# An eight-core vision-tower kernel: in the first attention all products of query and key with decay powers go to VectorE, none to Pool

## The chip, the cores and the metric
The kernel is one program that runs on the 8 cores of one Trainium2 chip, each on its part of the tokens. The metric is device time in microseconds of the slowest core; lower is better. Each core has TensorE (matrix products into PSUM), VectorE, ScalarE, Pool (GpSimd) and SyncE, which here issues the transfers.

## The reference, cut to what matters
A vision tower of four layers, each an attention and a feed-forward part with residuals, after a patch embedding. The first attention is a linear one with a decay per head and channel:

```python
Q = (xn @ WQ.T + bQ).reshape(batch, seq_len, N_HEADS, D_HEAD)   # K, V alike
gate = jax.nn.silu(xn @ Wg.T + bg).reshape(batch, seq_len, N_HEADS, D_HEAD)
alpha = jax.nn.sigmoid(alpha_logit)
def step(h, qkv):
    q, k, v = qkv
    h = alpha[None, :, :, None] * h + k[:, :, :, None] * v[:, :, None, :]
    o = jnp.einsum('bhi,bhij->bhj', q, h)
    return (h, o)
...
y = (o * gate).reshape(batch, seq_len, D_INNER) @ WO.T + bO
return residual + y
```

So the output of token t is the sum over earlier tokens s of (sum over channels of q_t k_s alpha^(t-s)) v_s. There are 16 heads of 64 channels, worked on as 8 pairs of heads (128 partitions), and 257 tokens.

## The kernel before, in words
Each engine has its own instruction order, written out by hand; semaphores tie the engines together. The first attention runs over the 8 pairs n = 0 to 7.

**TensorE** (`a0_pe`): `project(n)` computes query and key, feature-major, into PSUM banks 0 and 1 (12 matmuls at line 272), then the values, token-major, into bank 7 (lines 388 and 390), then the gate's projection into bank 2 (6 matmuls, line 272). `scores(n)` builds the causal score matrix from blocks of several sizes at line 410: 16-wide blocks from q16 with kA and kB, 32-wide from q32 and k32, 64-wide from q64 and k64, 128-wide from q128 and k128, and a last one of a single query column taken from `q0` itself. `mix(n)` (lines 436 to 441) multiplies masked scores with values, `output(n)` (line 449) applies the output weights. The order in the loop is mix(n), scores(n+1), output(n), project(n+2). Ahead of the loop stand project(0), five clock-keeping matmuls (written as `keep_clock(pe, 5)`, line 189), scores(0), project(1).

**ScalarE** (`a0_act`): for each pair it copies query and key with their biases from PSUM to SBUF (`q0`, line 519, and `k0`, line 520, 257 columns each), computes the gate (line 522) and rounds the weights of pair n+2 (line 499).

**VectorE** (`a0_dve`): `prep(n)` forms q16, q32, kB, kA and k32 as (PSUM + bias) x power with `scalar_tensor_tensor` (the helper `powered`, line 566), and `lastp`, a product of one column of `q0` and `k0` (line 575). `tokens(n)` adds the values' bias (lines 581, 582). `gate(n)` is lines 593 to 598, `split(n+2)` line 532, `mask(n+1)` line 588, `add(n)` line 603. In the loop the order is gate(n), split(n+2), mask(n+1), (from n = 4 a piece of the next feed-forward's weights, line 792), add(n), prep(n+2), tokens(n+2).

**Pool** (`a0_pool`): clears two tiles and then forms q64, q128, k64 and k128 for each pair from the SBUF copies `q0` and `k0` with `tensor_tensor` (lines 634 to 638).

`scores(n)` waits for both: `a0_prep`, which VectorE raises after k32, and `a0_prepg`, which Pool raises after k128. The next `project` waits for `a0_prep` too. SyncE loads the weights into a ring of 8 slots, freed by the output matmuls.

Of the kernel before, what the change touches and what calls it, by code (L numbers as in the profile page):

```python
# [10 lines left out]
P = 128  # L11
# [4 lines left out]
N = 257  # L16
# [15 lines left out]
HP = 8  # L32
# [65 lines left out]
def build(nc, dram, out):  # L98
# [3 lines left out]
    ALU = mybir.AluOpType  # L102
    ACT = mybir.ActivationFunctionType
    AX = mybir.AxisListType
    ctx = ExitStack()
    with ctx:
# [5 lines left out]
        def sem(name):  # L112
            if name not in sems:
                assert len(sems) < 157, sorted(sems)
                sems[name] = ctx.enter_context(nc.semaphore(name))
            return sems[name]
# [35 lines left out]
        ps = ctx.enter_context(nc.psum_tensor("ps", [P, 8, BANK], f32))  # L152
# [5 lines left out]
        def vec(name):  # L158
            a, b = VECS[name]
            return vecs[:, a:b]  # L160
# [6 lines left out]
        def over(row, n):  # L167
            return row.unsqueeze(1).broadcast_to([row.shape[0], n, row.shape[1]])

        def raw(what, which=0):  # L170
            k = PLACE[what, which]
            return ring[:, k % RING, 0:LOADS[k][2]]

        def loaded(eng, what, which=0):

            k = PLACE[what, which]
            eng.wait_ge(sem(f"ring{k % RING}"), 16 * (k // RING + 1))
# [77 lines left out]
        def ready_table(act, func):  # L255
            act.activation(epsc[:, 4:5], epsc[:, 0:1], func)
# [88 lines left out]
        powt, powr = ar.take("powt", HP, NEXP), ar.take("powr", HP, NEXP)  # L345
        lga = ar.take("lga", 4, HP)
        q0, k0, g0 = ([ar.take(f"{x}{i}", N) for i in range(2)] for x in ("q0", "k0", "g0"))
        q16, kA, kB = ar.take("q16", 16, 16), ar.take("kA", 8, 16), ar.take("kB", 8, 32)
        q32, k32 = ar.take("q32", 4, 32), ar.take("k32", 4, 32)
        q64, k64 = ar.take("q64", 2, 64), ar.take("k64", 2, 64)  # L350
        q128, k128 = ar.take("q128", P + 1), ar.take("k128", 2, P)
# [5 lines left out]
        E0 = -EMIN  # L357

        def R(e):
            return EMAX - e  # L360

        def a0_pe(pe):
# [38 lines left out]

            def scores(n):
                pe.wait_ge(sem("a0_prep"), n + 1)
                pe.wait_ge(sem("a0_prepg"), n + 1)

                def block(r0, r1, c0, lhs, rhs):
                    for h in range(2):
                        rows = slice(64 * h, 64 * h + 64)
                        x = rhs[rows]
                        yield pe.matmul(ps[r0:r1, 4 + h, c0:c0 + x.shape[1]], lhs[rows], x, start=True, stop=True)  # L410

                def blocks(*args):
                    for _ in block(*args):
                        pass

                for i in range(2):
                    cb = i * SC0
                    for m in range(4):
                        g = 4 * i + m
                        blocks(32 * m, 32 * m + 16, cb + 32 * m, kA[:, g, :], q16[:, 2 * g, :])  # L420
                        blocks(32 * m, 32 * m + 32, cb + 32 * m + 16, kB[:, g, :], q16[:, 2 * g + 1, :])
                    for m in range(2):
                        g = 2 * i + m
                        blocks(64 * m, 64 * m + 32, cb + 64 * m + 32, k32[:, g, :], q32[:, g, :])
                    blocks(0, 64, cb + 64, k64[:, i, :], q64[:, i, :])
                blocks(0, P, P, k128[:, 0, :], q128)
                for mm in block(0, P, SC0 + P, k128[:, 1, :], q0[n % 2][:, 2 * P:N]):
                    mm.then_inc(sem("pair_s"), 1)
# [47 lines left out]
        def powers(act, pairs):  # L476
            for m in pairs:
                act.activation(powt[:, m, :], vec("expo"), ACT.Exp, scale=lga[:, 3, m:m + 1])
                act.activation(powr[:, m, :], vec("expo_r"), ACT.Exp, scale=lga[:, 3, m:m + 1]).then_inc(sem("a0_pow"), 1)
# [14 lines left out]
        def a0_act(act):  # L494
            def split(n):
                loaded(act, "a0", n)
                if n >= 2:
                    act.wait_ge(sem("a0_proj"), 2 * n - 2)
                act.copy(wh[n % 2], raw("a0", n)[:, 0:3 * C * P]).then_inc(sem("pair_wh"), 1)

            split(0)
            split(1)
            powers(act, range(1, 2))
            n0.act(act, lambda: powers(act, range(2, 3)))
            for i, c in n0.parts:
                act.activation(rs0[:, 0, c], ps[:, 2 + i, 0:c.stop - c.start], ACT.Ln, bias=epsc[:, 0:1]).then_inc(sem("a0_log"), 1)
            for i, c in n0.parts:
                act.wait_ge(*n0.done(i))
                for k in range(C):
                    ins = act.activation(xs[0][:, k, c], XN[:, k, c], ACT.Identity, bias=vec("ln_beta")[:, k:k + 1])  # L510
                ins.then_inc(sem("pair_xh"), 1)
            for i, c in n0.parts:
                act.wait_ge(sem("a0_log"), i + 1)
                act.activation(rs0[:, 1, c], rs0[:, 0, c], ACT.Exp, scale=-0.5).then_inc(sem("a0_rstd"), 1)
            powers(act, range(3, HP))
            for n in range(HP):
                w = raw("a0", n)
                act.wait_ge(sem("a0_proj"), 2 * n + 1)
                act.activation(q0[n % 2], ps[:, 0, 0:N], ACT.Identity, bias=w[:, 1280:1281]).then_inc(sem("a0_q"), 1)
                act.activation(k0[n % 2], ps[:, 1, 0:N], ACT.Identity, bias=w[:, 1281:1282]).then_inc(sem("pair_qk"), 1)  # L520
                act.wait_ge(sem("a0_proj"), 2 * n + 2)
                act.activation(g0[n % 2], ps[:, 2, 0:N], ACT.Silu, bias=w[:, 1283:1284]).then_inc(sem("a0_vg"), 1)
                if n + 2 < HP:
                    split(n + 2)
                if n >= 4:
                    f0.high_up(act, 0, n - 4)
            ready_table(act, ACT.Ln)

        def a0_dve(dve):
# [27 lines left out]
            def prep(n):  # L557
                up, down = powt[:, n, :], powr[:, n, :]
                q, k = q0[n % 2], k0[n % 2]
                bq, bk = (raw("a0", n)[:, 1280 + x:1281 + x] for x in range(2))  # L560

                def view(bank, w):
                    return ps[:, bank, 0:2 * P].rearrange("p (a b) -> p a b", b=w)

                def powered(to, x, bias, power):
                    return dve.scalar_tensor_tensor(to, x, bias, power, ALU.add, ALU.mult)

                dve.wait_ge(sem("a0_pow"), n + 1)
                dve.wait_ge(sem("a0_q"), n + 1)
                powered(q16, view(0, 16), bq, over(up[:, E0 - 8:E0 + 8], 16))  # L570
                powered(q32, view(0, 64)[:, :, 32:64], bq, over(up[:, E0:E0 + 32], 4))
                dve.wait_ge(sem("pair_qk"), n + 1)
                powered(kB, view(1, 32), bk, over(down[:, R(24):R(24) + 32], 8))
                powered(kA, view(1, 32)[:, :, 0:16], bk, over(down[:, R(8):R(8) + 16], 8))
                dve.tensor_tensor(lastp[:, n % 2:n % 2 + 1], q[:, N - 1:N], k[:, N - 1:N], ALU.mult)
                powered(k32, view(1, 64)[:, :, 0:32], bk, over(down[:, R(32):R(32) + 32], 4)).then_inc(sem("a0_prep"), 1)

            def tokens(n):
                w = raw("a0", n)
# [46 lines left out]
        def a0_pool(pool):  # L626
            for h in range(2):
                pool.memset(at0[h], 0.0).then_inc(sem("a0_zero"), 1)
            for n in range(HP):
                up, down = powt[:, n, :], powr[:, n, :]  # L630
                pool.wait_ge(sem("a0_pow"), n + 1)
                pool.wait_ge(sem("a0_q"), n + 1)
                q, k = q0[n % 2], k0[n % 2]
                pool.tensor_tensor(q64, q[:, 0:2 * P].rearrange("p (a b) -> p a b", b=P)[:, :, 64:P], over(up[:, E0:E0 + 64], 2), ALU.mult)
                pool.tensor_tensor(q128, q[:, P:N], up[:, E0:E0 + P + 1], ALU.mult)
                pool.wait_ge(sem("pair_qk"), n + 1)
                pool.tensor_tensor(k64, k[:, 0:2 * P].rearrange("p (a b) -> p a b", b=P)[:, :, 0:64], over(down[:, R(64):R(64) + 64], 2), ALU.mult)
                pool.tensor_tensor(k128, k[:, 0:2 * P].rearrange("p (a b) -> p a b", b=P), over(down[:, R(P):R(P) + P], 2), ALU.mult)\
                    .then_inc(sem("a0_prepg"), 1)

        h_a0 = (sem("pair_added"), HP + 1)


# [1599 lines left out]
```

## Time and profile before

| | |
|---|---|
| time, median of 3 runs | 646.86 us (646.69 to 663.68) |
| the profiled execution's own time | 647.76 us |
| its span, slowest core (core 1) | 646.2 us (cores: 635.5 to 646.2) |
| busy: PE, VectorE, ScalarE, Pool | 598.6, 413.3, 311.1, 91.0 us |
| chain that ended last | PE 74%, VectorE 9%, issue 8%, ScalarE 7% |

The first attention lies between about 27 and 94 us. The page gives each engine's busy time and the chain of work that ended last; the timelines give single instructions, where "x2" merges two alike and the durations of neighbours can overlap a little, so that the cost of one in a run is the distance between two starts. In the chain each piece runs up to the start of the next.

### The profile page before, as it was taken

The numbers are of one execution on the slowest core, as the hardware profiler recorded it, in microseconds if no ns is written. First come the engines' busy times: TensorE is split into PE (matmuls) and PEld (weight loads), VectorE is DVE, ScalarE is ACT, GpSimd is POOL, SyncE is SP. The second block draws the span as 40 slices with busy tenths as digits, with TensorE's granted clock in tenths as the row PEclk, the third lists the DMA queues.
The fourth block names the chain that finished last, engine by engine and source line by source line (L and its number), as shares of the span: only waits on it lengthen the run. The fifth ranks groups of instructions, "written<-read, shape, count | busy, mean of one in ns | idle before, by whom it ended". The sixth has DMA issues, their size and how long they took to land.

```text
span 646.2 us, 15673 instructions; the slowest of 8 cores (635.5 to 646.2 us)
## 1 busy us (share of the span) xinstructions
PE 598.6 (93%) x5277; PEld 553.3 (86%) x5277; DVE 413.3 (64%) x1007; ACT 311.1 (48%) x744; POOL 91.0 (14%) x122
## 2 busy tenths in 40 slices
PE   8799998989999999899997999999989899979997
PEld 7799788989999888799996764799988888869997
DVE  1677666986885577678876364489976268961101
ACT  2823226633644345457654235377653566624331
POOL 0122210013352000000000100000100065640100
PEclk9999899999999999999897999999996989999999
DMA  8713342198323046536531231028941100110950
GB/s 239 252 67 132 133 140 122 13 309 302 149 75 112 2 131 197 182 145 252 208 149 65 77 120 66 1 69 271 392 168 67 57 10 2 65 40 28 329 227 9
DMA packets 14283, 86.83 MB, mean 134 GB/s; under 512 B 1596, under 2 KB 2302, under 8 KB 6014
## 3 DMA queue, kind: packets, MB, share of 16 engines
q1 hardware_dynamic: 14206, 85.83, 38.0%
q8 instruction: 45, 0.74, 0.5%
q14 instruction: 32, 0.26, 0.1%
HBM read 85.62 MB, written 0.20 MB: 133 GB/s over the span
## 4 chain that ended last, share of the span: by engine, by line
PE 74%; DVE 9%; issue 8%; ACT 7%; DVEq 0%; ACTq 0%; POOL 0%; POOLq 0%
PE ps L272 34%; PE ps L749 4%; PE ps L1138 4%; PE ps L189 3%; PE ps L410 3%; PE ps L1823 2%; DVE hb L1970 2%; PE ps L449 1%; PE ps L1490 1%; PE ps L1312 1%; PE ps L1288 1%; PE ps L1278 1%; PE ps L388 1%; PE ps L1545 1%; PE ps L279 1%
## 5 line engine op out<-in xcount | busy, mean ns | idle before, releaser
L189 PE MATMUL ps<-mean_sb 128*128 128x128 f32 x346 | 47.4, 285 | 4.1 <-DVE HT L1415 1.6
L189 PEld LDWEIGHTS ps<-mean_sb 128*128 128x128 f32 x346 | 43.7, 199 | 7.1 <-issue 7.0
L1970 DVE TENSOR_TENSOR_SCAN hb<-dA,h,ps 128x256 f32<-128x256 f32 x64 | 42.4, 723 | 7.4 <-PE ps L1833 5.0
L1161 ACT ACTIVATE f0raw<-ps 128x516 f32<-128x516 f32 x36 | 21.9, 609 | 42.5 <-PE ps L272 40.5
L1241 POOL TENSOR_TENSOR HT<-HT,f0scaled 128x516 f32<-128x516 f32 x8 | 27.0, 3373 | 95.7 <-DVE f0scaled L1195 95.5
L1166 ACT ACTIVATE f3hid<-ps,vecs 128x130 f32<-128x130 f32 x64 | 20.2, 366 | 33.2 <-PE ps L749 33.2
L1823 PE MATMUL ps<-dg,dt 128*128 128x256 f32 x128 | 34.1, 389 | 0.9 <-DVE hb L1970 0.9
L1193 DVE SCALAR_TENSOR_TENSOR f3scaled<-ps,vecs,f3rows 128x130 f32<-128x130 f32 x16 | 4.9, 347 | 43.9 <-PE ps L1138 36.1
L1903 ACT ACTIVATE dA<-d,a3c 128x256 f32<-128x256 f32 x64 | 28.3, 500 | 8.1 <-DVE hb L1970 7.5
L749 PE MATMUL ps<-XN,ring 128*128 128x130 f32 x256 | 30.0, 275 | 0.7 <-DVE XN L240 0.7
L225 ACT ACTIVATE SQ<-XC 128x258 f32<-128x258 f32 (+1 forms) x17 | 7.1, 420 | 47.7 <-DVE XC L248 47.6
L1138 PE MATMUL ps<-f3hid,ring 128*128 128x130 f32 x256 | 30.0, 274 | 0.0
L749 PEld LDWEIGHTS ps<-XN,ring 128*128 128x128 f32 x256 | 29.2, 190 | 0.8 <-issue 0.8
L1138 PEld LDWEIGHTS ps<-f3hid,ring 128*128 128x128 f32 x256 | 29.3, 190 | 0.0
L1823 PEld LDWEIGHTS ps<-dg,dt 128*128 128x128 f32 x128 | 22.4, 194 | 4.0 <-issue 1.6
L272 PE MATMUL ps<-f0hid0hi,f0wd0hi 128*128 128x258 f32 x80 | 23.5, 294 | 2.1 <-DVE f0scaled L1195 2.1
L272 PE MATMUL ps<-f0hid0hi,f0wd0lo 128*128 128x258 f32 x80 | 23.3, 291 | 0.0
L272 PE MATMUL ps<-f0hid0lo,f0wd0hi 128*128 128x258 f32 x80 | 23.3, 291 | 0.0
L272 PE MATMUL ps<-xshi,f0wu0hi 128*128 128x258 f32 x76 | 21.7, 286 | 1.1 <-ACT f0raw L1161 1.1
L1344 ACT ACTIVATE at<-ps,nmax 128x257 f32<-128x257 f32 (+1 forms) x32 | 13.1, 422 | 19.8 <-DVE nmax L1394 19.8
L1699 POOL MEMSET vt<- 128x512 f32 x1 | 0.5, 524 | 153.7 <-DVE HT L1059 153.7
L1046 DVE SCALAR_TENSOR_TENSOR f1prod<-ps,vecs,f1sig 128x258 f32<-128x258 f32 x32 | 15.4, 481 | 9.4 <-ACT f1sig L1006 9.3
(749 smaller groups left out, 2097.9 us busy)
## 6 DMA issues: line engine op xcount, KB each, us to landing
ring<-in_w_f_up SPq DMA_DIRECT2D x33, 1024.0 KB, 5.9
ring<-in_w_f_dn SPq DMA_DIRECT2D x25, 1024.0 KB, 8.0
ring<-in_w_a SPq DMA_DIRECT2D x8, 706.0 KB, 16.9
ring<-in_w_a SPq DMA_DIRECT2D x8, 577.5 KB, 4.2
f2rowsb<-f_rows SPq DMA_DIRECT2D x1, 2193.0 KB, 17.6
f2rowsa<-f_rows SPq DMA_DIRECT2D x1, 1548.0 KB, 11.6
f1rowsb<-f_rows SPq DMA_DIRECT2D x1, 1032.0 KB, 10.5
ring<-in_w_a SPq DMA_DIRECT2D x1, 1024.0 KB, 4.9
```

The costliest lines, as they stand in the source:

```text
L189: pe.matmul(ps[:, bank, 0:P], x, x, start=True, stop=True)
L272: mm = pe.matmul(out, w[i], x[j], start=(first and n == 0), stop=(last and n == 2))
L410: yield pe.matmul(ps[r0:r1, 4 + h, c0:c0 + x.shape[1]], lhs[rows], x, start=True, stop=True)
L749: mm = pe.matmul(self.bank(u * f.groups + g, i), raw("f3_up", u)[:, col:col + P], XN[:, k, 0:w], start=(k == 0), stop=(k == C - 1))
L1046: ins = dve.scalar_tensor_tensor(q, x, vec("f1_b3")[:, s * f.mt + g:s * f.mt + g + 1], self.sig[G % 2], ALU.add, ALU.mult)
L1138: mm = pe.matmul(out, raw("f3_dn", u)[:, col:col + P], self.hid[u % 2][0][:, m, :], start=first, stop=last)
L1161: act.activation(self.raw[G % 3], self.bank_pair(G), ACT.Silu).then_inc(self.sem("sig"), 1)
L1166: ins = act.activation(self.hid[u % 2][0][:, m, :], self.bank(G, i), ACT.Relu, bias=vec("f3_b1")[:, u * f.mt + m:u * f.mt + m + 1])
L1241: pool.tensor_tensor(self.h[:, :, 0:w], self.h[:, :, 0:w], self.scaled[u % 2], ALU.add).then_inc(self.sem("added"), 1)
L1823: mm = pe.matmul(state_in(q)[:, :, t * P:(t + 1) * P], dt3[ct % 2][:, t, :], dg3[:, t, 2 * j:2 * j + 2, :], start=True, stop=True)
L1903: e = act.activation(dA3[q % DA][:, i, :], d3[:, ct, 1:N], ACT.Exp, scale=a3c[:, col:col + 1])
L1970: ins = dve.tensor_tensor_scan(hb3[q % HB][:, i, :], dA3[q % DA][:, i, :], state_in(q)[:, i, :], h03[:, ct, n:n + 1], ALU.mult, ALU.add)
```

## The change
VectorE's `prep` now forms all nine products, the four larger ones in the same manner as the five it had: from PSUM, with the bias, times the power. `a0_prep` is raised after the last of them, k128. TensorE's wait for Pool is gone, and Pool only clears its two tiles. ScalarE copies one column of query and key, the last, which `lastp` and the last score block read.

```diff
             def scores(n):
                 pe.wait_ge(sem("a0_prep"), n + 1)
-                pe.wait_ge(sem("a0_prepg"), n + 1)
...
-                act.activation(q0[n % 2], ps[:, 0, 0:N], ACT.Identity, bias=w[:, 1280:1281]).then_inc(sem("a0_q"), 1)
-                act.activation(k0[n % 2], ps[:, 1, 0:N], ACT.Identity, bias=w[:, 1281:1282]).then_inc(sem("pair_qk"), 1)
+                act.activation(q0[n % 2][:, N - 1:N], ps[:, 0, N - 1:N], ACT.Identity, bias=w[:, 1280:1281]).then_inc(sem("a0_q"), 1)
+                act.activation(k0[n % 2][:, N - 1:N], ps[:, 1, N - 1:N], ACT.Identity, bias=w[:, 1281:1282]).then_inc(sem("pair_qk"), 1)
...
                 powered(q16, view(0, 16), bq, over(up[:, E0 - 8:E0 + 8], 16))
                 powered(q32, view(0, 64)[:, :, 32:64], bq, over(up[:, E0:E0 + 32], 4))
+                powered(q64, view(0, P)[:, :, 64:P], bq, over(up[:, E0:E0 + 64], 2))
+                powered(q128, ps[:, 0, P:N], bq, up[:, E0:E0 + P + 1])
                 dve.wait_ge(sem("pair_qk"), n + 1)
                 powered(kB, view(1, 32), bk, over(down[:, R(24):R(24) + 32], 8))
                 powered(kA, view(1, 32)[:, :, 0:16], bk, over(down[:, R(8):R(8) + 16], 8))
                 dve.tensor_tensor(lastp[:, n % 2:n % 2 + 1], q[:, N - 1:N], k[:, N - 1:N], ALU.mult)
-                powered(k32, view(1, 64)[:, :, 0:32], bk, over(down[:, R(32):R(32) + 32], 4)).then_inc(sem("a0_prep"), 1)
+                powered(k32, view(1, 64)[:, :, 0:32], bk, over(down[:, R(32):R(32) + 32], 4))
+                powered(k64, view(1, P)[:, :, 0:64], bk, over(down[:, R(64):R(64) + 64], 2))
+                powered(k128, view(1, P), bk, over(down[:, R(P):R(P) + P], 2)).then_inc(sem("a0_prep"), 1)
...
-            for n in range(HP):
-                up, down = powt[:, n, :], powr[:, n, :]
-                pool.wait_ge(sem("a0_pow"), n + 1)
-                pool.wait_ge(sem("a0_q"), n + 1)
-                q, k = q0[n % 2], k0[n % 2]
-                pool.tensor_tensor(q64, ...)
-                pool.tensor_tensor(q128, ...)
-                pool.wait_ge(sem("pair_qk"), n + 1)
-                pool.tensor_tensor(k64, ...)
-                pool.tensor_tensor(k128, ...).then_inc(sem("a0_prepg"), 1)
```

## Rows read from the trace of the kernel before

**Rows 1.** Cores: span, mean granted clock of TensorE.
```profile
core 1: 646.2 us, clock 0.974
core 2: 643.5 us, clock 0.979
```

**Rows 2.** Windows, core 1: stretch, us; busy and count of PE, PEld, DVE, ACT, POOL; PEclk; DMA.
```profile
36.70:85.60 48.90, 47.10 (x847) 42.65 (x848) 35.29 (x100) 13.02 (x27) 11.24 (x24) 0.97 0.36 131
```

**Rows 3.** Timeline of ScalarE: start, us, line, tile; in brackets the idle time before.
```profile
26.88 0.46 ACT L519 ACTIVATE q<-ps,ring 128x257 f32<-128x257 f32 x1
...
48.95 0.48 ACT L519 ACTIVATE q<-ps,ring 128x257 f32<-128x257 f32 x1 [4.31 <-PE ps L272]
...
64.25 0.48 ACT L519 ACTIVATE q<-ps,ring 128x257 f32<-128x257 f32 x1 [3.73 <-PE ps L272]
...
82.74 0.48 ACT L519 ACTIVATE q<-ps,ring 128x257 f32<-128x257 f32 x1 [4.52 <-PE ps L272]
...
87.08 0.20 ACT L256 ACTIVATE epsc<-epsc 128x1 f32<-128x1 f32 x1
```

**Rows 4.** Timeline of VectorE, the pair n = 3 and lastp of the next.
```profile
49.53 0.74 DVE L566 SCALAR_TENSOR_TENSOR q<-ps,ring,powt 128x256 f32<-128x256 f32 x2 [1.24 <-ACT q L519]
50.19 0.47 DVE L566 SCALAR_TENSOR_TENSOR kB<-ps,ring,powr 128x256 f32<-128x256 f32 x1
50.58 0.34 DVE L566 SCALAR_TENSOR_TENSOR kA<-ps,ring,powr 128x128 f32<-128x128 f32 x1
50.84 0.72 DVE L575 TENSOR_TENSOR lastp<-q,k 128x1 f32<-128x1 f32 x1
51.48 0.34 DVE L566 SCALAR_TENSOR_TENSOR k<-ps,ring,powr 128x128 f32<-128x128 f32 x1
51.74 0.20 DVE L581 TENSOR_SCALAR vl<-ps,ring 128x1 f32<-128x1 f32 x1
...
52.72 0.94 DVE L532 TENSOR_TENSOR wl<-ring,wh 128x768 fp32r<-128x768 f32 x1
...
58.63 0.15 DVE L575 TENSOR_TENSOR lastp<-q,k 128x1 f32<-128x1 f32 x1
```

**Rows 5.** Groups by shape, 0 to 110 us: count, busy us, mean ns, idle before.
```profile
L519 ACT ACTIVATE q<-ps,ring 128x257 f32<-128x257 f32 x8 | 3.8, 475 | 32.1 <-PE ps L272 32.1
...
L566 DVE SCALAR_TENSOR_TENSOR q<-ps,ring,powt 128x128 f32<-128x128 f32 x8 | 2.7, 342 | 0.0
...
L231 ACT ACTIVATE SQ<-ps,epsc 128x129 f32<-128x129 f32 x6 | 2.2, 366 | 0.7 <-PE ps L218 0.5
...
L242 DVE SCALAR_TENSOR_TENSOR XN<-XC,vecs,SQ 128x129 f32<-128x129 f32 x4 | 1.1, 350 | 2.1 <-ACT SQ L234 2.1
```

**Rows 6.** The chain that ended last, core 1: start, us up to the next.
```profile
29.99 2.08 PE ps L410 x67
...
52.08 2.08 PE ps L410 x66
...
67.30 1.97 PE ps L410 x61
69.27 1.39 issue
...
78.07 2.08 PE ps L410 x66
...
85.62 2.03 PE ps L410 x65
```

**Rows 7.** Timeline of Pool, the product k128 of two pairs.
```profile
50.81 0.73 POOL L638 TENSOR_TENSOR k<-k,powr 128x256 f32<-128x256 f32 x1
...
58.62 0.76 POOL L638 TENSOR_TENSOR k<-k,powr 128x256 f32<-128x256 f32 x1
```

**Rows 8.** Windows, core 1, columns as in rows 2.
```profile
71.00:73.00 2.00, 2.00 (x8) 1.67 (x6) 1.63 (x3) 0.00 (x0) 0.00 (x0) 0.50 0.04 8
```

**Rows 9.** The chain of core 2, the same pair's scores.
```profile
67.12 2.08 PE ps L410 x66
```

More of the change, by code:

```diff
@@ L628, in a0_pool @@
                 pool.memset(at0[h], 0.0).then_inc(sem("a0_zero"), 1)
-            for n in range(HP):
-                up, down = powt[:, n, :], powr[:, n, :]
-                pool.wait_ge(sem("a0_pow"), n + 1)
-                pool.wait_ge(sem("a0_q"), n + 1)
-                q, k = q0[n % 2], k0[n % 2]
-                pool.tensor_tensor(q64, q[:, 0:2 * P].rearrange("p (a b) -> p a b", b=P)[:, :, 64:P], over(up[:, E0:E0 + 64], 2), ALU.mult)
-                pool.tensor_tensor(q128, q[:, P:N], up[:, E0:E0 + P + 1], ALU.mult)
-                pool.wait_ge(sem("pair_qk"), n + 1)
-                pool.tensor_tensor(k64, k[:, 0:2 * P].rearrange("p (a b) -> p a b", b=P)[:, :, 0:64], over(down[:, R(64):R(64) + 64], 2), ALU.mult)
-                pool.tensor_tensor(k128, k[:, 0:2 * P].rearrange("p (a b) -> p a b", b=P), over(down[:, R(P):R(P) + P], 2), ALU.mult)\
-                    .then_inc(sem("a0_prepg"), 1)
         h_a0 = (sem("pair_added"), HP + 1)
```

## The prediction
> **What bounds the kernel now.** I read the list of cores first: core 1 ends last at 646.2 us, core 2 ends at 643.5 [rows 1]. The profiled execution's own time is 647.76 us, the median of the runs shown is 646.86. So the median lies 0.66 above the span of the profile's slowest core; I make the sum against that span and add 0.66 at the end.
>
> Next, the windows view of the stage that the diff touches. From the second pair's scores to the last pair's, 36.7 to 85.6 us, TensorE is busy for 47.1 of 48.9 us, VectorE for 35.3, ScalarE for 13.0 and Pool for 11.2 [rows 2]. TensorE bounds the stage, and what delays it is the only thing that costs time.
>
> Then the timelines of one pair and the chain of work that ended last around the place where TensorE starts a pair's scores. Call A the start of ScalarE's copy of the query (line 519). Everything in a pair can be counted from A, because the projection that releases this copy is also what TensorE runs on from. In the last pair A is 82.74 [rows 3] and the scores start at 85.62 [rows 6], A + 2.88; in five of the eight pairs it is 2.88 or 2.89. TensorE does not idle there: the token-major projection, the third projection and the mix fill the time, so 2.89 is at or close to its own floor. VectorE's prep releases the same start. In the pair with A = 48.95 it overran that: its last product, k32, started at 51.48 and took 0.34 [rows 4], and TensorE started at 52.08 [rows 6], A + 3.13, of which 0.24 it idled. From the end of k32 (51.82) to the start of the scores are 0.26 us. I take 0.25 as the price of that hand-over. In the other pairs the prep arrives within a few tenths of the floor, or with it. That is the main reading: TensorE's floor and VectorE's prep end together now, so there is nearly no cover for a longer prep.
>
> **The change, part by part.** (a) The start of the prep. Now VectorE starts its first product at 49.53 [rows 4], 0.58 after A: the copy of 257 columns lasts 0.48 and 0.10 follows [rows 3]. The one-column copy has no row. The nearest with the same kind of bias and a PSUM source are 129 columns at 366 ns and 257 at 475 ns [rows 5], 0.85 ns a column, so one column comes to 0.26 us. The lower bound is an ACTIVATE of one column from SBUF, 0.20 [rows 3]; the upper is the 129 columns' own 0.37, as if width cost nothing below them. I take 0.26, which follows the nearest form. The prep then starts at A + 0.36 instead of A + 0.58. The key's copy follows in the same way and ends long before VectorE comes to the keys.
> The Trainium skill (ScalarE: Activation LUTs, section on what ACT_TABLE_LOAD costs) puts an ACTIVATE with a per-partition bias at about 280 ns plus 0.833 ns an element, so 0.28 us for one column, as an estimate from that page; the sum below would be 0.2 us more by it.
>
> (b) The products. Starts in the timeline give what one costs in a run of them: kB (256 columns) 50.19 to 50.58, 0.39; kA (128) 50.58 to 50.84, 0.26; k32 (128) 51.48 to 51.74, 0.26; q16 and q32 together 49.53 to 50.19, 0.66 [rows 4]. Four are added: q64 (128), q128 (129), k64 (128) at 0.26 each and k128 (256) at 0.39, 1.17 us. They have the form of the five there (a PSUM tensor, a bias column, a power from SBUF), so the price is a row of this trace; at the worst they don't overlap and cost their full 0.34 [rows 5].
> A rule that speaks against the edit: the Trainium skill (VectorE: DVE Perf Modes, the errata cycle table and the rules for kernel authors) has a PSUM operand cost 62 cycles more than an SBUF one and advises copying to SBUF first when many operations follow. By it the four products would cost about 0.26 us a pair more than from the copied query, as an estimate. The rows don't bear it out: 342 ns for 128 columns from PSUM against 350 ns for 129 from SBUF at line 242 [rows 5].
>
> (c) lastp. This product of one column takes 0.72 at 50.84, because Pool's k128 (50.81 to 51.54) reads and writes SBUF at that moment; at 58.63 it got in first and took 0.15, and Pool's k128 took 0.76 instead [rows 4, 7]. Without Pool it is 0.15, or 0.07 to the next start.
>
> (d) Pool's 32 multiplications vanish, with TensorE's second wait. Its last product ends at 51.54 in pair A = 48.95, before k32 ends, but at 59.38 in the next [rows 7], where it is the later of the two and lies within 0.25 of TensorE's start: there too the old start is the one counted above. Its absence gives (c) and nothing more.
>
> Sum for one pair, from A: 0.36, then q16 0.40, q32, q64, q128 0.26 each (1.18), kB 0.39, kA 0.26, lastp 0.07, k32 0.26, k64 0.26 (1.24), k128 to its end 0.48, hand-over 0.25. The scores start at A + 3.51. Against 2.89 that is 0.62 us a pair. Of the eight pairs, five pay 0.62; the one with A = 48.95 pays 3.51 - 3.13 = 0.38; the first (A = 26.88, start 29.99, 3.11) pays 0.40; the one with A = 64.25 started at 67.30 for an issue gap and pays 0.46 [rows 3, 6]. Total 5 x 0.62 + 0.38 + 0.40 + 0.46 = 4.34 us.
>
> Does a later wait absorb it, or grow? Behind the last product on VectorE stand tokens, lastv, gate, the weight split and then the mask, which waits for the scores. Before, from the start of the next instruction after the prep (51.74) to the end of the split (52.72 + 0.94) are 1.92 us; now that run begins at the scores' start less 0.33, and ends 1.6 after it, while the scores take 2.08 [rows 4, 6]. So VectorE still reaches the mask before its input is there, 0.5 us early, and mask, add and the next prep keep their distance to TensorE. VectorE had 0.6 us idle ahead of the mask and 1.2 us ahead of the prep; the stage gives VectorE 1.17 - 0.3 more per pair of about 8.2 us, and it does not become the bound throughout. After the last pair nothing gives the time back: TensorE's chain runs straight on. Ring loads are released by the output matmuls and shift with them; no engine but Pool waits for a transfer in this stage.
>
> Span 646.2 + 4.3 = 650.5, median 651.2.
>
> **The rivals.**
> 1. *TensorE's wait inside the scores goes away.* On core 1 the chain has 1.39 us of issue at 69.27, inside one pair's scores, and behind it the granted clock is 0.50 of full speed, that is 1.2 GHz [rows 6, 8]. From these scores to the next are 10.77 us (67.30 to 78.07), and from the next to the last 7.55 (78.07 to 85.62) [rows 6]: the wait costs 3.2 with its clock. Core 2 runs the same scores in 2.08 without it [rows 9]. It looks like instructions that arrive late. Now TensorE comes there some 3 us later and pauses 0.6 longer, so they may be there. Core 1 would gain 3.2 and core 2 would end last: 643.5 + 4.5 + 0.66 = 648.7 us. Against it: five cores show the same wait at the same place. Chance 0.17.
> 2. *One drop of the clock.* The gap ahead of the first scores grows from 1.11 to about 1.5 us, the length of the one after which the clock fell. A drop costs 3.2 - 1.39 = 1.8: 653.0 us. Against: ten clock-keeping matmuls stand ahead of it, and 1.11 did no harm there. Chance 0.11.
> 3. *The clock falls in every pair*, because each now has a gap of 0.6 ahead of sparse scores: 8 x 1.8 = 14.4 more, 665.6 us, over 2% slower. It decides only if it falls in five pairs or more (9 us). The gap of 0.24 did nothing. Chance 0.05.
> 4. *Not slower.* Pool disturbs VectorE's products too, not only lastp; alone each would take 0.06 us less, 0.20 and 0.33. The nine products then shrink by 0.54, the prep (2.90 from its start) to 2.36. It is free at 2.89 - 0.36 - 0.25 = 2.28. Time: 651.2 - 8 x 0.54 = 646.9 us. Against: k32 takes 0.34 at 51.48, when Pool is done with all but its last 0.06 us, which is also the mean of the eight q32, 342 ns [rows 4, 5]; the same holds for the 129 columns of line 242, where Pool has no work, 350 ns [rows 5]. Chance 0.05.
> The Trainium skill (TensorE: Matmul & The Clock Gate, section on what is happening) says that the clock is low by default and activity releases it; this is the rule behind rivals 2 and 3.
>
> **How the numbers follow.** The forecast has 0.62: 651.2 us, with its own range of 650.5 to 653.8, from the copy's bounds (-0.5, +0.9) and products that overlap less (32 x 0.08 = 2.6). The range for 8 in 10 reaches to rival 1 and, upwards, to the forecast plus one more such wait of 3.2: 647.9 to 654.5. This is within 2% (12.9 us, about what a measurement of this kernel tells from no change) in all cases but rival 3: slower 0.05, faster 0.01, same 0.94.
>
> **What the profile after would show.** VectorE's first product 0.36 after A; starts of 0.26 and 0.39 for the added ones; lastp at 0.15 in all eight; the scores at A + 3.5 with an idle TensorE of about 0.6 ahead of them, released by k at line 566; mask still waiting for TensorE. The forecast is wrong if the scores start near A + 2.9, if VectorE comes late to the mask, or if the granted clock falls in this stage elsewhere than at 70 us.

## The result and the profile after

| | before | after |
|---|---|---|
| time, median of 16 runs each | 647.51 us | 648.40 us |
| ratio after to before | | 1.0031, 95% interval 1.0015 to 1.0046 |
| the profiled execution: time, span | 647.76, 646.2 us | 648.35, 646.8 us |
| cores, from the earliest end to the last | 635.5 to 646.2 us | 643.2 to 646.8 us |
| busy: PE, VectorE, ScalarE, Pool | 598.6, 413.3, 311.1, 91.0 | 596.5, 419.3, 307.6, 75.9 us |

The ratio and every comparison below use the runs outside the chip's slower state, 9 of the 16 before and 13 of the 16 after, whose medians are 646.86 and 648.29 us.

The change costs 0.31%, 2.0 us (1.0 to 3.0); forecast were 4.3, which lies outside that interval. It is a loss clear of noise and far within 2%.

The list of cores after; in the profile of before, core 1 and core 2 stood at 646.2 and 643.5 [rows 1].

```profile
core 1: 643.2 us, clock 0.980
core 2: 644.9 us, clock 0.993
...
core 6: 646.8 us, clock 0.976
```

The second pair of the changed kernel on core 6, answering to [rows 3, 4] (start, us, line, tile, idle before). ScalarE:

```profile
34.07 0.26 ACT L518 ACTIVATE q<-ps,ring 128x1 f32<-128x1 f32 x1 [3.76 <-PE ps L272]
```

VectorE:

```profile
34.43 1.26 DVE L565 SCALAR_TENSOR_TENSOR q<-ps,ring,powt 128x256 f32<-128x256 f32 x4 [0.89 <-ACT q L518]
35.61 0.47 DVE L565 SCALAR_TENSOR_TENSOR kB<-ps,ring,powr 128x256 f32<-128x256 f32 x1
36.00 0.34 DVE L565 SCALAR_TENSOR_TENSOR kA<-ps,ring,powr 128x128 f32<-128x128 f32 x1
36.26 0.15 DVE L576 TENSOR_TENSOR lastp<-q,k 128x1 f32<-128x1 f32 x1
36.33 0.99 DVE L565 SCALAR_TENSOR_TENSOR k<-ps,ring,powr 128x128 f32<-128x128 f32 x3
37.24 0.21 DVE L584 TENSOR_SCALAR vl<-ps,ring 128x1 f32<-128x1 f32 x1
```

And the chain that ended last, which in [rows 6] stayed on TensorE and now runs through VectorE:

```profile
36.41 0.92 DVE k L565 x3
37.33 0.14 issue
37.47 2.08 PE ps L409 x67
...
69.98 0.14 issue
70.11 2.08 PE ps L409 x66
72.19 1.45 issue
73.64 0.16 PE ps L409
73.80 1.81 PE ps L448 x4
75.61 2.29 PE ps L272 x12
```

What to see: A, the start of ScalarE's query copy, is 34.07, and the first product starts 0.36 after it. The four query products take 1.18 (34.43 to 35.61), the three last key products 0.91 from the start of the first to the start of what follows them (36.33 to 37.24); lastp is at 0.15. From the end of the last product (37.33) to the scores are 0.14 us, and the scores start at A + 3.40. Seven of the eight pairs of every core start between 3.37 and 3.40 after A; the fifth starts at A + 3.77. The groups by shape say the same for all eight pairs (count, busy us, mean ns, idle before), beside [rows 5]:

```profile
L565 DVE SCALAR_TENSOR_TENSOR k<-ps,ring,powr 128x128 f32<-128x128 f32 x16 | 4.8, 343 | 0.0
...
L565 DVE SCALAR_TENSOR_TENSOR k<-ps,ring,powr 128x256 f32<-128x256 f32 x8 | 3.8, 474 | 0.0
...
L518 ACT ACTIVATE q<-ps,ring 128x1 f32<-128x1 f32 x8 | 2.1, 259 | 35.4 <-PE ps L272 35.4
...
L576 DVE TENSOR_TENSOR lastp<-q,k 128x1 f32<-128x1 f32 x8 | 1.2, 149 | 0.0
```

And the wait view of 0 to 110 us (engine, line, releaser: us, times, longest), first before on core 1, then after on core 6:

```profile
PE ps L410 <- DVE k L566: 1.3, 2, 1.1
```

```profile
PE ps L409 <- DVE k L565: 5.3, 8, 1.4
```

TensorE now waits for VectorE in all eight pairs, not in two.

### The profile page after: what moved, and what is told of

It is laid out like the page before. It is cut to its first block, busy times and chain, and to the rows that moved or that the text cites. A ratio compares the mean times of both kernels' runs of the same rounds, so it can differ in the third digit from the quotient of the medians.

```text
span 646.8 us, 15641 instructions; the slowest of 8 cores (643.2 to 646.8 us)
## 1 busy us (share of the span) xinstructions
PE 596.5 (92%) x5277; PEld 552.2 (85%) x5277; DVE 419.3 (65%) x1039; ACT 307.6 (48%) x744; POOL 75.9 (12%) x90
## 3 DMA queue, kind: packets, MB, share of 16 engines
HBM read 85.62 MB, written 0.20 MB: 133 GB/s over the span
## 4 chain that ended last, share of the span: by engine, by line
PE 69%; DVE 13%; issue 9%; ACT 8%; DVEq 1%; ACTq 0%; POOL 0%; POOLq 0%
PE ps L272 31%; PE ps L740 4%; PE ps L1129 4%; PE ps L189 3%; PE ps L409 3%; PE ps L1814 2%; PE ps L448 1%; PE ps L1481 1%; DVE hb L1961 1%; PE ps L1303 1%; PE ps L1279 1%; DVE k L565 1%; DVE q L565 1%; PE ps L1824 1%; PE ps L1269 1%
## 5 line engine op out<-in xcount | busy, mean ns | idle before, releaser
L272 PE MATMUL ps<-xslo,f0wu0hi 128*128 128x258 f32 x76 | 21.4, 282 | 0.0
```

Source lines behind the costliest of these rows:

```text
L272: mm = pe.matmul(out, w[i], x[j], start=(first and n == 0), stop=(last and n == 2))
```

## The experiments

The experiments ran on three chips (the kernel before had a median of 654.5, 646.2 and 652.7 us on them), so each kernel is compared with the kernel before on its own chip. "Mean" is the span averaged over the eight cores and the runs, minus that of the kernel before; by the scatter of the runs it is good to 0.4 to 1.1 us. "Scores start" and "scores last" are the values of most pairs in the kernel's profile; scores last from their first matmul to the first one of the output behind them. (The chain that ended last shows 2.08 for the same 2.01, as it takes up the output's matmuls 0.07 later.)

| kernel | scores start at A + | scores last | mean, us | ratio, 95% interval |
|---|---|---|---|---|
| before | 2.75 to 3.14 | 2.01 | | |
| after | 3.39 | 2.01 | +2.8 | 1.0036 (1.0011 to 1.0061) |
| full copies | 3.61 | 2.01 | +4.4 | 1.0062 (1.0040 to 1.0084) |
| extra wait | 3.50 | 2.01 | +3.5 | 1.0037 (1.0014 to 1.0061) |
| Pool makes k128 | 3.11 | 2.01 | +1.0 | 0.9997 (0.9977 to 1.0017) |
| block order | 3.39 | 1.73 | +2.4 | 1.0037 (1.0013 to 1.0060) |
| split of before | 2.82 | 1.73 | -2.7 | 0.9947 (0.9930 to 0.9965) |
| two-stage, first | 2.82 | 1.74 | -4.6 | 0.9898 (0.9866 to 0.9929) |
| two-stage, again | 2.82 | 1.74 | -4.1 | 0.9929 (0.9905 to 0.9953) |
| Pool traffic | 3.68 | 2.01 | +6.4 | 1.0102 (1.0063 to 1.0140) |
| late delay | as before | 2.01 | +8.3 | 1.0124 (1.0085 to 1.0164) |
| delay in each pair | 4.17 | 2.03 | +8.7 | 1.0139 (1.0100 to 1.0177) |

**Is it the length of the prep?** Theory 1: yes. Theory 2: the prep is hidden and the loss comes from waits that moved. The first kernel splits the hand-over; small products and lastp come first, and q64 and q128, which stood ahead of kB, move behind k32. TensorE runs the 64-wide blocks of both halves after all smaller ones.

```diff
-                powered(k32, ..., 4))
+                powered(k32, ..., 4)).then_inc(sem("a0_small"), 1)
+                powered(q64, ...); powered(k64, ...); powered(q128, ...)
                 powered(k128, ...).then_inc(sem("a0_prep"), 1)
...
             def scores(n):
-                pe.wait_ge(sem("a0_prep"), n + 1)
+                pe.wait_ge(sem("a0_small"), n + 1)
...
-                    blocks(0, 64, cb + 64, k64[:, i, :], q64[:, i, :])
+                pe.wait_ge(sem("a0_prep"), n + 1)
+                for i in range(2):
+                    blocks(0, 64, i * SC0 + 64, k64[:, i, :], q64[:, i, :])
```

> All nine products stay on VectorE, but the semaphore is split: the five small products (and lastp) come first and release the 16- and 32-wide score blocks, the four large ones come behind and release the 64- and 128-wide blocks, which TensorE now runs last. Theory 1 (the length of the prep up to its hand-over is what costs): the scores start again near A + 2.8 to 2.9 (A is the start of ScalarE's query copy; 3.39 in the changed kernel, 2.75 to 3.13 before), the distance between two pairs falls from 8.07 to about 7.5 us, the large products are ready by about A + 3.3, before TensorE has done the small blocks, and the run is 3.5 to 4.6 us faster than the changed kernel, ratio to the kernel before about 0.996 to 1.000. Theory 2 (the prep is hidden, and the small loss comes from shifted instruction waits): the time stays within 1 us of the changed kernel, ratio about 1.003.

The chain of this kernel's slowest core stays on TensorE again, with no idle time ahead of the scores:

```profile
42.68 0.59 PE ps L441 x4
43.27 0.22 PE ps L442 x4
43.49 1.74 PE ps L409 x75
45.23 1.06 PE ps L450 x4
```

VectorE's last product runs from 43.38 to 43.86, after the scores have begun, and costs nothing. The version gains 1.0% on the kernel before, more than the 0.4% at most that I expected; a second measurement gave 0.7%. This kernel changes two things, the hand-over and the order of the blocks, and its scores last 1.74 instead of 2.01 us, so it does not weigh the prep alone. The next two kernels leave the blocks as they are.

The second undoes only the short copies (both lines back to `ps[:, 0, 0:N]` and `ps[:, 1, 0:N]`).

> The changed kernel with one part undone: ScalarE copies all 257 columns of query and key again, VectorE still makes all nine products. Theory 1: VectorE's first product starts 0.58 instead of 0.36 us after A, the scores at A + 3.61 instead of 3.39, 8 pairs x 0.22 = 1.8 us slower than the changed kernel, ratio to before about 1.006. Theory 2: no change against the changed kernel, ratio about 1.003.

A + 3.59 to 3.62 in seven of eight pairs (six on one core), as expected, and 1.0062. The mean rises by 4.4 us against 2.8 for the changed kernel (on another chip): 1.6, for 8 x 0.22 = 1.8 expected. That speaks against theory 2, which had no change. The short copy is a gain, and without it the move to VectorE costs 0.6%.

The middle dose leaves k128 to Pool, from a full copy of the key:

```diff
-                powered(k64, ..., 2))
-                powered(k128, ...).then_inc(sem("a0_prep"), 1)
+                powered(k64, ..., 2)).then_inc(sem("a0_prep"), 1)
...
+            for n in range(HP):
+                pool.wait_ge(sem("pair_qk"), n + 1)
+                pool.tensor_tensor(k128, k0[n % 2]..., over(powr[:, n, R(P):R(P) + P], 2), ALU.mult).then_inc(sem("a0_prepg"), 1)
```

> A middle dose: Pool makes the largest product, k128, from a full copy of the key; VectorE the other eight, the query's copy stays one column wide, TensorE waits for both. Theory 1: the prep ends 0.39 us earlier; scores at A + 3.1 (2.86 to the end of k64 plus 0.25 with two waits, 3.0 if the second wait is free), about 2.2 us faster than the changed kernel, ratio to before 0.999 to 1.001. lastp is undisturbed, since Pool's product is done before VectorE comes to it. Theory 2: the time of the changed kernel, ratio about 1.003.

A + 3.11 and 0.9997: both as theory 1 had them, and not the 1.003 of theory 2. Pool's product ran from 35.13 to 35.77 and lastp started at 36.55, undisturbed at 0.15. Three further lengths of the prep up to the hand-over give three start times, each within 0.1 us of what was worked out before the run, and with the changed kernel four times in the same order. Theory 2 is out.

**The hand-over of 0.25 that became 0.14.** The extra wait is on a semaphore that is always met.

```diff
                 pe.wait_ge(sem("a0_prep"), n + 1)
+                pe.wait_ge(sem("a0_q"), n + 1)
```

> The changed kernel with one more wait on TensorE behind the wait for the prep, on the query copy's semaphore, which is always met by then. In the changed kernel 0.14 us pass from the end of VectorE's last product to the scores, in the kernel before 0.25, where two waits stood there. Theory A (the second wait instruction costs TensorE's sequencer about 0.11 us even when it is met): 0.25 again, scores at A + 3.50, 8 x 0.11 = 0.9 us slower than the changed kernel. Rival B (the longer hand-over of before came from something else, Pool's traffic or the kind of last product): 0.14 stays, the scores at A + 3.39, no change of time.

The chain of its slowest core, to be read against 37.33 above:

```profile
36.74 0.92 DVE k L566 x3
37.67 0.24 issue
37.91 2.08 PE ps L410 x67
```

0.24 instead of 0.14, and the scores at A + 3.50 in nearly all pairs. So here a second wait, even when it is met, costs TensorE 0.1 us behind the one that is late. That was in the kernel before, and the change removed it. In time it is 0.7 us of the mean; the ratios overlap, so the time alone would not have shown it.

**The order of the blocks.** The changed kernel with the 64-wide blocks after all smaller ones, one semaphore as before.

> The changed kernel with TensorE's score blocks in the order of the two-stage version (16- and 32-wide ones of both halves first, then the 64-wide, then the 128-wide), but with the one semaphore after all nine products. In the two-stage version the scores took 1.73 instead of 2.01 us. If the order of the blocks alone gives that: scores start at A + 3.39, take 1.73, 7 to 8 x 0.28 = 2.2 us less than the changed kernel, ratio to before about 0.9997. If the 1.73 came from something else (the gap ahead of the blocks lets their weights be loaded, or TensorE waits less between them): 2.01 stays, ratio 1.003.

The scores took 1.73 instead of 2.01, so the order alone gives that; why it does was not tried. The time did not follow: mean +2.4 against +2.8. In the profiles the stage (the first attention, from the first A to the start of the last residual additions) was 1.9 us shorter on the average core than in the changed kernel beside it (67.8 against 69.7), and the rest of the program 0.9 longer, for no reason that was found. The wait of 1.3 to 1.9 us inside the sixth pair's scores, for which the profile names no releaser, struck seven of eight cores in this profile, against three of eight and six of eight in the two of the changed kernel.

**Does the gain need the move to VectorE?** The kernel before, with the wait for Pool moved behind the small blocks:

```diff
                 pe.wait_ge(sem("a0_prep"), n + 1)
-                pe.wait_ge(sem("a0_prepg"), n + 1)
...
-                    blocks(0, 64, cb + 64, k64[:, i, :], q64[:, i, :])
+                pe.wait_ge(sem("a0_prepg"), n + 1)
+                for i in range(2):
+                    blocks(0, 64, i * SC0 + 64, k64[:, i, :], q64[:, i, :])
```

> The kernel before (Pool makes the four large products, full copies) with TensorE's wait for Pool moved behind the 16- and 32-wide blocks, in the two-stage version's block order. It tells whether the 1.0% of the two-stage version needs the move to VectorE at all. If the split and the block order carry it: scores start at A + 2.8 to 2.9 (VectorE's k32 still suffers from Pool at lastp, up to 3.0), take 1.73, ratio to before 0.992 to 0.996. If the move to VectorE matters as well (no Pool at lastp, prep 0.22 earlier): the two-stage version stays ahead by 0.1 to 0.3 us a pair, 1 to 2.5 us in all. If nothing of this counts: ratio 1.000.

0.9947, with the scores at A + 2.82. So the split with the order carries more than half of the gain without any move. The repeat of the two-stage version was to say how much the move adds:

> The two-stage version (nine products on VectorE, small ones released first, small blocks first) on the chip of this call, for its distance to the kernel before beside the split of the kernel before (0.9947). From the local times it should lead by a little: scores at A + 2.8 in both, pair distance 7.38 against 7.21 us there, first pair's scores 0.2 to 0.8 earlier. So by the local times 0.994 to 0.996; by the first measurement of it 0.990.

0.9929 (0.9905 to 0.9953), on another chip; means -4.1 and -2.7. Of the 4.1, about 1.6 are the pairs themselves (61.6 us for the stage on its shortest core, against 63.2 in the first profile before); the average core of this profile lies only 0.4 above its shortest, against 2.5 in that profile of the kernel before, and none of the eight shows a low clock anywhere in the stage. The two intervals overlap, so whether the move to VectorE adds anything on top of the split stays open. Both beat both kernels.

**Pool's traffic.** The changed kernel, with Pool multiplying SBUF pieces of the old sizes into a tile that nobody reads (VectorE waits for it once, ahead of the last pair's gate):

```diff
+            for n in range(HP):
+                pool.wait_ge(sem("pair_qk"), n + 1)
+                pool.tensor_tensor(dump[:, 3 * P:5 * P]..., over(up[:, 0:P], 2), over(down[:, 0:P], 2), ALU.mult)   # and three of 128
```

> The changed kernel with Pool multiplying four SBUF pieces of the old sizes into a tile of its own in every pair (its results are used by nobody; VectorE waits once, at the end, for it). It shows what Pool's traffic alone does to VectorE. If Pool and VectorE exclude each other only where VectorE has two SBUF inputs and no PSUM one: the nine products keep their 342 and 476 to 484 ns, lastp rises from 0.15 to between 0.3 and 0.7, the scores start at A + 3.5 to 3.9, 1 to 4 us slower than the changed kernel, ratio 1.005 to 1.009. If Pool slows the products as well (the rival of the prediction): their durations rise above 342 and 484 ns. If Pool does nothing: ratio 1.003.

VectorE's groups in this kernel:

```profile
L566 DVE SCALAR_TENSOR_TENSOR q<-ps,ring,powt 128x128 f32<-128x128 f32 x16 | 4.8, 343 | 0.0
...
L566 DVE SCALAR_TENSOR_TENSOR q<-ps,ring,powt 128x256 f32<-128x256 f32 x8 | 3.9, 484 | 9.2 <-ACT q L519 9.2
...
L577 DVE TENSOR_TENSOR lastp<-q,k 128x1 f32<-128x1 f32 x8 | 3.5, 434 | 0.0
```

The products with a PSUM operand keep their 343 and 484 ns, lastp goes from 149 to 434. So Pool and VectorE get in each other's way at lastp and not at the products. By the rule of the Trainium skill (SBUF — State Buffer, section "SBUF: two separate sides", at the reading of the diagram) VectorE meets Pool's lock when it has two SBUF inputs and Pool reads SBUF, and the products here have one input in PSUM; the trace agrees, with 434 ns for lastp and 343 for a product. The ratio of 1.0102 is above the 1.009 I had as the most, though its interval holds that. Four cores run at a low clock behind the second pair's scores, and lose 1.6 us there (9.95 us from one A to the next instead of 8.35), which I had not reckoned with.

**Where did the other half of the 4.3 us go?** Two more profiles, of the kernel before and of the changed one, unchanged on one chip.

> The kernel before, unchanged, for the span of every core in every run and a second profile. The first attention was 4.5 us longer in the changed kernel as a mean over the eight cores (70.1 against 65.7), the time of the slowest core rose by 2.0 only. Theory S (spread): in the kernel before the cores lie further apart, since the wait inside one pair's scores and the clock drop behind it strike some of them, and the slowest core rises less than the mean: the mean over the cores rises by 3 to 4.5 us from this run to the changed kernel's on the same chip, the distance from the mean to the slowest core is 1 to 2 us larger here. Rival R (rest): the mean rises by about 2 us too, and the rest of the program after the first attention is some 2 us shorter in the changed kernel. Ratio to before 1.000.

> The changed kernel, unchanged, on the same chip as the run of the kernel before. Ratio about 1.003. Theory S: mean over the cores 3 to 4.5 us above that of the kernel before, cores closer together. Rival R: mean 2 us above, the part after the first attention shorter by about 2 us on the average core.

The stage on a core without the wait and without a low clock: kernel before, core 0 of the first profile, timelines of ScalarE and VectorE:

```profile
26.77 0.46 ACT L519 ACTIVATE q<-ps,ring 128x257 f32<-128x257 f32 x1
...
89.95 0.76 DVE L603 TENSOR_TENSOR HT<-HT,ps 128x257 f32<-128x257 f32 x2 [0.76 <-PE ps L449]
```

Changed kernel, core 3 of the second profile:

```profile
26.87 0.24 ACT L518 ACTIVATE q<-ps,ring 128x1 f32<-128x1 f32 x1
...
94.70 0.75 DVE L606 TENSOR_TENSOR HT<-HT,ps 128x257 f32<-128x257 f32 x2 [0.76 <-PE ps L448]
```

63.2 and 67.8 us: 4.6 more (4.3 against the shortest of the kernel before's second profile, 63.5). Averaged over the cores, waits and clock drops included, the stage was 65.7 and 66.2 us before, 70.1 and 69.7 after: 3.5 to 4.5 more.

The waits and drops changed places. In the two profiles of the kernel before, 12 of 16 cores have the wait inside the sixth pair's scores, 11 of them with 1.2 GHz behind it, and no core has a low clock elsewhere in the stage. In the two of the changed kernel it is 9 of 16 with the wait and 6 with the drop there, but 4 have one behind the first pair's scores and 3 behind the fifth pair's, each time after an idle TensorE (1.4 us ahead of the first scores, 0.9 ahead of the fifth). Windows of the changed kernel, first profile, core 4 (columns as in [rows 2]), around the end of the first scores:

```profile
29.00:30.00 1.00, 0.23 (x34) 0.26 (x35) 1.00 (x5) 0.85 (x2) 0.00 (x0) 1.00 0.25 90
30.00:31.00 1.00, 1.00 (x79) 0.85 (x59) 0.90 (x4) 0.00 (x0) 0.00 (x0) 1.00 0.12 51
...
32.00:33.00 1.00, 1.00 (x6) 1.00 (x6) 1.00 (x2) 0.00 (x0) 0.00 (x0) 0.52 0.06 16
```

TensorE stood idle for 1.38 us and starts the scores at 29.77, so that it is busy for 0.23 of this microsecond; some 2 us later the granted clock is half, 1.2 GHz. From this core's first A to its second are 8.25 us, 7.20 on core 6: a drop costs 1.05 us here (0.8 to 1.1 on the four cores), and 1.6 behind the fifth pair's scores (core 1: 10.04 instead of 8.44).

But over all runs on that chip the spans rose by 2.8 in the mean (640.8 to 643.5) and by 2.2 on the slowest core (644.2 to 646.5). So the spread theory covers only 0.5 us (the distance from mean to slowest core, 3.5 and 3.0), and against the 4.3 to 4.6 of an undisturbed core some 1.6 are missing on the average core. In the profiles the rest of the program was 1.0 us shorter after on the first chip and 0.7 longer on the second, which settles nothing for the rival.

Two known delays were put into the kernel before to see who gives back. The first in `output(7)`, `keep_clock(pe, 44)` for `keep_clock(pe, 4)`:

> The kernel before with 40 more clock-keeping matmuls ahead of the last pair's output, where TensorE's chain runs straight on (20 of them took 2.23 us in the changed kernel's trace, so 40 are 4.46). It delays the end of the first attention by a known amount, outside the eight pairs. The changed kernel's undisturbed cores needed 4.3 to 4.6 us more for the stage, the mean over the cores rose by 2.8 and the slowest core by 2.2. If the rest of the program takes nothing back: mean over the cores and slowest core +4.4, ratio to before 1.0069. If the rest takes back 1 to 2 us (fewer waits for instructions or for transfers): mean +2.5 to 3.5, ratio 1.004 to 1.0055.

The second in every pair's scores:

```diff
                 pe.wait_ge(sem("a0_prepg"), n + 1)
+                for _ in range(5):
+                    pe.matmul(ps[:, 4, SCW:BANK], mean_mat, mean_sb[:, 0:BANK - SCW], start=True, stop=True)
```

> The kernel before with five matmuls of 126 columns more behind the two waits of every pair's scores, 5 x 0.11 = 0.55 us a pair, 4.4 us in all: the delay of the changed kernel in its place, but with TensorE busy instead of idle. If the loss is given back inside the stage (the wait within one pair's scores and the clock drop behind it shrink when TensorE comes later): mean over the cores +2.8, ratio about 1.004, like the changed kernel's. If it is given back after the stage, this and the late delay agree. If the idle gap itself matters (clock), this one loses less than the changed kernel. If nothing is given back: +4.4, ratio 1.0068.

Both delays were twice what I had meant: the trace has two records for each of these matmuls, and I had taken "x20" for 20. The chains show the sizes. The end of the stage in the kernel before, core 0:

```profile
87.84 1.09 PE ps L189 x8
```

The same place with the late delay, core 3:

```profile
88.47 0.22 PE ps L441 x4
88.69 10.02 PE ps L189 x88
98.71 0.88 PE ps L449 x4
```

And one pair with the delay in each, core 2:

```profile
64.77 1.31 PE ps L406 x10
66.08 2.03 PE ps L412 x65
68.11 1.06 PE ps L451 x4
```

Late, 88 records took 10.02 where 8 took 1.09: a delay of 8.9 us, and the mean rose by 8.3. In the pairs, a core needed 73.5 us for the stage instead of 63.2 to 63.5, some 10.1 more, and the mean rose by 8.7. So of a late delay the rest of the program takes back 0.6 of 8.9, which is no more than the scatter of the mean (0.6), and of delays inside the pairs 1.4 of 10.1 are given back. There the place can be seen: in this profile none of the eight cores has the wait inside the sixth pair's scores, against six of eight in both profiles of the kernel before and four of eight with the late delay, whose pairs are those of the kernel before, and the average stage (74.0) is only 0.5 above the shortest, where it was 2.5 to 2.7 above it before. Nor does any of its cores show a low clock in the stage: this kernel is slower than the changed one, but past the first pair its TensorE idles at most 0.3 us ahead of a pair's matmuls, where the changed kernel's idles 0.5 to 0.9.

## Why the prediction was right, and where it was off

- **What bounds.** TensorE's floor and the prep's end coincided, with hardly any cover. Right: the start times of the four prep lengths follow from it, TensorE waits for VectorE in all eight pairs, and VectorE still comes to the mask 0.5 us early (0.53 on core 1).
- **Luck in the number.** The forecast of 651.2 and its own range of 650.5 to 653.8 missed the measured 648.40. The wide range held it only because it reached down to rival 1, whose 648.7 is near by another road: core 2, which was to end last there, has the wait now and ended at 644.9, and core 6 ended last with a wait and a clock drop of its own.
- **The start of the prep**, 0.26 for the copy and 0.36 after A: measured 0.259 and 0.36. The estimate from the Trainium skill (ScalarE: Activation LUTs, section on what ACT_TABLE_LOAD costs) was about 0.28; the trace lies 0.02 below it.
- **The products**, 0.26 and 0.39: measured the same, 341 to 344 and 474 ns full length. The rule of the Trainium skill by which a PSUM operand costs VectorE more than an SBUF one (VectorE: DVE Perf Modes, the errata cycle table) did not enter the sum, as the same form with the same source was in the trace; no run made these products from the SBUF copy on VectorE, so what that would save is not shown.
- **lastp** at 0.15: right, and the run with Pool's traffic shows the cause.
- **The hand-over, 0.25, was mis-sized.** It measured 0.14. It had held a second wait that the change removes, and (d) had counted that removal at nothing. Eight times 0.11 is 0.9 us less.
- **The old starts were misread.** The chain's piece of the last pair begins at 85.62, but TensorE's timeline of core 1 has the first score matmul earlier:

```profile
85.55 0.25 PE L410 MATMUL ps<-q,kA 64*16 64x16 f32 x8
```

  That is A + 2.81, and 2.82 in the fifth pair; only three of the eight pairs stand at 2.88 to 2.90, not five. With the starts as they are, the sum is 8 x 3.51 - 23.6 = 4.5 us and not 4.34.
- **Not foreseen:** in the fifth pair VectorE starts its first product 0.38 later on every core, at A + 0.74 instead of 0.36, and the scores start at A + 3.77. The chain of core 6 names no releaser for it:

```profile
58.27 0.27 ACT q L518
...
58.59 0.42 issue
59.01 0.17 DVE q L565
```

  The two sizes explain the local sum: 4.5 - 0.9 + 0.4 = 4.0. Measured, the pairs' starts of before, core 1, sum to 23.6 us after their A and those of a changed core to 27.5, some 3.9 more.
- **The step from the local sum to the slowest core failed.** I added the sum to the slowest core's span. A core without waits and drops did lose 4.3 to 4.6 us, the average core 2.8, the slowest 2.0 to 2.2. The prediction's own sign of being wrong came too: the granted clock fell in this stage elsewhere than in the sixth pair, on 7 of 16 cores.
- **Rival 1**, that the wait on core 1 would go, was right for core 1 and for some others: 9 of 16 cores still have it, of 12. **Rival 2**, a drop behind the first scores, came on 4 of 16 cores, at 0.8 to 1.1 us instead of the 1.8 I gave it; the kernel before, whose gap there is 0.8 to 1.3 us, shows none at that place in its two profiles. The Trainium skill (TensorE: Matmul & The Clock Gate, section on what is happening) has the clock low by default and released by activity; the traces agree in so far as all seven drops followed an idle TensorE, but twelve of the 16 cores had the same or a longer gap ahead of the first scores and kept their clock there. **Rival 3**: no drop in each pair, but three behind the fifth pair's scores, where the gap is 0.9 us instead of 0.5. **Rival 4** is ruled out: the products keep their lengths without Pool, and with its traffic put back.

What stays open: most of the 1.6 that the average core gets back, what the wait in the sixth pair and the late start in the fifth are, why the block order alone gained no time, and whether the two-stage version owes anything to the move.

## What to carry to other kernels

When two engines release the same step and arrive together, moving work from one onto the other costs its length less what the move frees. In the pair with A = 48.95 these are 1.17 us of products, less 0.22 for the earlier start, 0.57 for a lastp that Pool no longer holds up and 0.11 for the second wait: 0.27, and the start went from A + 3.13 to 3.39. Price the work from the same form in the trace, and count the waits that go too: here a second wait behind a late one cost TensorE 0.1 us. Ask first whether all of the work must be done at the hand-over: releasing the small products first, with the blocks in the order that suits it, was worth more (0.5% to 1.0%) than any choice of engine tried here. And a sum for one core is not yet the time of the slowest of eight: look at which cores carry accidental waits and clock drops, and expect these to move.

## What the runs showed that I had not expected

- A wait that is already met costs about 0.1 us on TensorE when it follows a late one (0.14 to 0.24 us of hand-over).
- The same 48 score matmuls of a pair take 1.73 us in one order and 2.01 in another.
- Idle gaps of 0.9 to 1.4 us on TensorE ahead of the scores were followed by 1.2 GHz on some cores of the changed kernel and not on others, and gaps of 1.6 us ahead of the first scores on none of the three cores that had them; with gaps of at most 0.4 us there (two-stage, both profiles), and with gaps of 0.8 to 1.4 us ahead of the first scores alone (delay in each pair), no core shows a low clock in the stage. In the split of before one core of eight does behind the first scores, after a gap of 0.4 us and a wait of 0.9 inside them.
- The wait in the sixth pair's scores comes and goes with the kernel's timing: none of eight cores with 1.3 us more in each pair, three and six of eight in the changed kernel, seven of eight with the other block order. As one kernel differs that much between two profiles, a single profile says little but in the first case.
- The trace has two records for each 128-column fp32 matmul; a group's count is not the number of instructions written. The ten clock-keeping matmuls that the prediction counted ahead of the first scores are five.
